# The order of TensorE's products in a step of a gated cross-attention block on eight cores

## The chip, the cores and the metric

The kernel runs on all 8 cores of one Trainium2 chip, the same program on each with 2 of the 16 batch items. The metric is the device time of the slowest core in microseconds. A core has TensorE (PE, with its weight loads as PEld), VectorE (DVE), ScalarE (ACT), GpSimd (POOL) and a sync engine (SP) that issues the DMAs. Each runs its own queue in order; they meet by semaphores.

## The reference

Sizes: 16 items, 256 query tokens of width 128, 1601 context tokens, 16 query heads over 4 key-value heads of width 64; 8 experts with hidden size 512, the top 2 chosen.

```python
Q, K, V = layernorm(x) @ Wq, ctx @ Wk, ctx @ Wv     # heads; rotary on Q and K
scores = Q @ K.T * 64**-0.5 + rel_pos_bias[:, |i - j|]   # clipped at 383
attn = softmax(where(mask, scores, -1e9))
x = x + tanh(g_x) * ((attn @ V) @ Wo)
xt = layernorm(x); p = softmax(xt @ gate.T)
y = sum over top 2 of w_e * (gelu(xt @ w1[e] + b1[e]) @ w2[e] + b2[e])
x = x + tanh(g_f) * y
```

## The kernel before, in words

A core has 8 units (`UNITS`), one for each of its 2 items and 4 key-value heads. A unit holds 4 query heads of 256 tokens, 1024 query columns, and is worked through in 13 steps (`KT`), one for each tile of 128 keys (65 in the last).

The softmax needs the row maximum first. So while unit u is worked through, the maxima of unit u+1 are made: 32 products `chunk(u + 1, i)` (L770), each of 128 queries by 320, 320, 481 or 480 keys (`CHUNKS`), into the two PSUM banks pa0 and pa1 in turn. `PA_STEPS` spreads them: 2 in each of the steps 0 to 3, 4 in each of 4 to 9, none in 10 to 12. VectorE reduces each (L1094 with the position table for those of 320, L1097 for the rest), and a product waits until the one before the last is reduced (`take`, L726). VectorE's `maxima` (L1104) in step 9 and TensorE's `turn_maxima` (L787) in step 10 close the maxima, and a DMA writes them as a row of Q.

Scores of step t+1 are four products of 512 columns: for each half hf a high one (L808, 66 rows) and a low one (L813, 128 rows), into one of two PSUM tiles. In the tiles 0 to 4 (`NEAR` is 5) VectorE adds the position table (L1119). ScalarE takes the exponential (L595) into a ring of 4 buffers E. TensorE multiplies E by the values (`times_v`, L833, float32, two column halves side by side), one step later. GpSimd adds the E tiles up (L461, L466) for the denominator; in unit 7 VectorE takes some of these sums. The sum becomes a denominator by a product with ones in step 4 of the next unit (`denominator`, L849); ScalarE makes its reciprocal (L610, L612), GpSimd multiplies (`normalise`, L491) in step `NORM_STEP`, and TensorE's `out_proj` (L860) in step `OUT_STEP` (11, but 8 in unit 7) adds to the result by way of VectorE's `residual` (L1141).

Beside that, keys and queries of later pairs of units are prepared in rounds (`prep_round`, L734 to L736 on TensorE, six products into the bank mp; L1067, L1068 and L1076 on VectorE). `PREP` puts them at the end of the steps 1 to 8 of unit 0, 4 to 9 and 11 of units 1 and 3, and 5 to 8 of units 2 and 4; units 5 to 7 have none. In unit 0 the rounds of the steps 1 to 3 are "at once": ahead of the value products on TensorE and in the same step on VectorE. All other rounds are worked off by VectorE in the next step, between the reductions of the first two and the last two chunks. `values` (L761) prepares value tiles in a few steps (`V_STEPS`).

TensorE's order in a step is written out by hand (L968 to L1006): for each half high score, chunk, low score; then denominator, output projection, rounds at once; the third chunk; the value products of the step before; the fourth chunk; then rounds and the rest. Step 12 has value products, the first scores of the next unit and no chunks. Behind unit 7 come the experts (`up`, `down`, L896 to L925).

Of the kernel before, what the change touches and what calls it, by code (L numbers as in the profile page):

```python
# [32 lines left out]
NEAR = 5  # L33
# [41 lines left out]
PREP = {(0, r - AHEAD + 1): (1, r) for r in range(AHEAD, ROUNDS)}  # L75
# [8 lines left out]
V_AHEAD, V_FIRST = 2, 6  # L84
V_STEPS = {(2, 9): 0, (2, 10): 1, (2, 12): 2, (3, 0): 3, (3, 1): 4, (3, 2): 5, (3, 12): 6}
CTX_UNIT, FRONT_UNIT = 1, UNITS - 1
NORM_STEP = 6
OUT_STEP = (11,) * (UNITS - 1) + (8,)

W_AFTER = {4: (0, 1), 6: (2,), 7: (3,)}  # L90
# [7 lines left out]
def rows(t):  # L98

    return min(128, S2 - t * 128)  # L100
# [11 lines left out]
def at_once(u, t):  # L112

    return u == 0 and t + 1 < NEAR

def copied(pairs):

    return 32 * pairs - 16

def flamingo_block(nc, x, ctxT, mask, g_x, g_f, wq, wk, wv, wo2, bias_f, bias_far, gateT, w1, b1T, w2, b2,
# [8 lines left out]
    with ctx:  # L131
# [96 lines left out]
        op, mp = bank["op"], bank["mp"]  # L228
        bank.update({f"st{i}": stp[i // 2][:, i % 2 * 512:i % 2 * 512 + 512] for i in range(4)})

        def maxima_bank(v, i):

            return f"st{i % 4}" if v == 0 else f"pa{i % 2}"
# [194 lines left out]
        def _(pool):  # L428
# [53 lines left out]
            def context_low(b, i):  # L482
                k0, n = CTX_PARTS[i]
                pool.wait_ge(s["ctx_hi"], 2 * b + i + 1)
                pool.tensor_tensor(ctx_hl[:, 1, k0:k0 + n], ctx_f[:, k0:k0 + n], ctx_hl[:, 0, k0:k0 + n], ALU.subtract)\
                    .then_inc(s["ctx_lo"], 1)

            def normalise(u):
                pool.wait_ge(s["rden_up"], 2 * u + 2)
                pool.wait_ge(s["o_sb"], u + 1)  # L490
                pool.tensor_tensor(onorm[:, :], oraw[:, :], rden[:, :], ALU.mult).then_inc(s["on_up"], 1)  # L491
# [19 lines left out]
            for u in range(UNITS):  # L511
                for t in range(KT):
# [4 lines left out]
                    if u == CTX_UNIT and t in (2, 3):  # L517
                        context_low(1, t - 2)
                    if u and t == NORM_STEP:
                        normalise(u - 1)  # L520
# [202 lines left out]
        def _(pe):  # L723
            frees = {}

            def take(bk, *read_out):  # L726

                if bk in frees:
                    pe.wait_ge(*frees[bk])
                frees[bk] = read_out  # L730
# [7 lines left out]
            def prep_round(q, r, bk):  # L738

                b, p = divmod(q, 2)  # L740
                if ROUNDS * q + r < ROUNDS + AHEAD:
                    take(bk, s["rope_mul"], ROUNDS * q + r + 1)
                else:
                    take(bk, s["rope_add"], ROUNDS * q + r + 1)
                if r < KROUNDS:
                    n, k0 = min(KC, S2 - r * KC), r * KC
                    half = int(k0 >= CTX_PARTS[1][0])
                    pe.wait_ge(s["ctx_hi"], 2 * b + half + 1)
                    pe.wait_ge(s["ctx_lo"], 2 * b + half + 1)
                    w, m = [wk_hl[:, a, p] for a in range(2)], [ctx_hl[:, a, k0:k0 + n] for a in range(2)]  # L750
                else:
                    n, h = M, r - KROUNDS
                    if q == 1:
                        pe.wait_ge(s["wq1_lo"], 1)
                    w, m = [wq_hl[:, a, p, h] for a in range(2)], [xnT[:, a, b * M:(b + 1) * M] for a in range(2)]
                for i in range(2):
                    c = slice(i * PR, i * PR + PR)
                    last = three(bank[bk][:, i * KC:i * KC + n], w[0][:, c], w[1][:, c], m[0], m[1])
                last.then_inc(s["rope_ps"], 1)
# [10 lines left out]
            def chunk(v, i):  # L770

                g = v % HKV
                if v == 0 and i % (QT * NCH) == 0:
                    pe.wait_ge(s["direct_up"], 3 + i // (QT * NCH))
                if i == 0:
                    if v:
                        pe.wait_ge(s["k1_in"], copied(v // 2 + 1))
                        pe.wait_ge(s["q1_in"], copied(v // 2 + 1))
                    pe.wait_ge(s["row_in"], 32 * max(v // 2 + 1, 2))
                hq, c = divmod(i, NCH)  # L780
                k0, n, _ = CHUNKS[c]
                bk = maxima_bank(v, i)
                take(bk, s["pa_max"], PA * v + i + 1)
                pe.matmul(bank[bk][:, 0:n], Q1[0:MROW + 1, g, hq * 128:(hq + 1) * 128], K1[0:MROW + 1, g, k0:k0 + n],  # L784
                          start=True, stop=True).then_inc(s["pa_ps"], 1)
# [6 lines left out]
            def scores(u, t, hf, high):  # L792

                n, r, g = KT * u + t, rows(t), u % HKV
                first = bool(high) == (t > 0)
                if hf == 0 and first:
                    if n < 2:
                        pe.wait_ge(s["pa_max"], PA)  # L800
                    else:
                        pe.wait_ge(s["e_up"], n - 1)
                cols, k = slice(hf * 512, hf * 512 + 512), slice(t * 128, t * 128 + r)
                o = stp[n % 2][0:r, cols]
                if high:
                    if t == 0 and hf == 0:
                        pe.wait_ge(s["max_in"], 16 * (u + 1))
                    last = pe.matmul(o, K1[0:XROW + 1, g, k], Q1[0:XROW + 1, g, cols], start=first, stop=not first)  # L808
                else:
                    if t == 0 and hf == 0:  # L810
                        pe.wait_ge(s["k2_in"], 64 * (u // 2 + 1))
                        pe.wait_ge(s["q2_in"], 64 * (u // 2 + 1))
                    last = pe.matmul(o, K2[:, g, k], Q2[:, g, cols], start=first, stop=not first)  # L813
                if not first and hf == 1:
                    last.then_inc(s["st_ps"], 1)
                elif not first and t == 0:
                    last.then_inc(s["st_half"], 1)
# [19 lines left out]
            def denominator(u):  # L837

                take("mp", s["rden_up"], 2 * u + 1)
                parts = (u % 2,)  # L840
                if u < UNITS - 1:
                    pe.wait_ge(s["sum_up"], (KT - 1) * (u + 1))
                else:
                    pe.wait_ge(s["sum_up"], (KT - 1) * u + pool_sums(u, KT - 1))
                    pe.wait_ge(s["sum_dve"], len(DVE_SUMS) - 1)
                    parts = (u % 2, (u + 1) % 2)
                for i in parts:
                    for hf in range(2):
                        last = pe.matmul(mp[hf * D:hf * D + D, :], ones[:, 0:D], esum[:, i, hf * 512:hf * 512 + 512],  # L849
                                         start=(i == parts[0]), stop=(i == parts[-1]))  # L850
                last.then_inc(s["den_ps"], 1)
# [114 lines left out]
            for u in range(UNITS):  # L966
                following = u + 1 < UNITS
                for t in range(KT):  # L968

                    chunks = list(range(PA_FROM[t], PA_FROM[t + 1])) if following else []  # L970
                    if t == KT - 1:
                        times_v(u, t - 1)
                    if t + 1 < KT:
                        for hf in range(2):
                            scores(u, t + 1, hf, 1)
                            if hf < len(chunks):
                                chunk(u + 1, chunks[hf])
                            scores(u, t + 1, hf, 0)
                    elif following:
                        first_scores(u + 1)  # L980
                    if t == 4 and u:
                        denominator(u - 1)
                    if t == OUT_STEP[u] and u:
                        out_proj(u - 1)
                    if (u, t) in PREP and at_once(u, t):
                        prep_round(*PREP[u, t], "mp")
                    early = 2 if (u, t) == (0, 4) else 3
                    for i in chunks[2:early]:
                        chunk(u + 1, i)

                    if KT * u + t and t < KT - 1:
                        times_v(*last_step(u, t))
                    for i in chunks[early:]:
                        chunk(u + 1, i)
                    if t == 10 and following:
                        turn_maxima(u + 1)
                    if (u, t) in PREP and not at_once(u, t):
                        prep_round(*PREP[u, t], "mp")
                    if (u, t) == (0, 0):
                        values(0, V_FIRST, "mp")  # L1000
                    if (u, t) in V_STEPS:
                        values(1, V_STEPS[u, t], "mp")
                    if u == FRONT_UNIT and t == 4:
                        turn_tokens(0)
                    if u == FRONT_UNIT and t == 6:
                        gate_logits(0)  # L1006
# [430 lines left out]
```

## Time and profile before

| what | value |
|---|---|
| median of 3 runs | 420.41 us (419.59 to 451.07) |
| the profiled execution | 421.13 us |
| its span, slowest core (core 7) | 419.3 us |
| spans of the eight cores | 413.4 to 419.3 us |
| TensorE busy | 91% |
| VectorE, GpSimd busy | 67%, 67% |
| ScalarE busy | 47% |
| the units 0 to 6 of the attention | about 56 to 324 us |
| unit 7 and its end | about 324 to 364 us |
| experts | to 419.3 us |

A matmul's record has a start and a modelled end, and records overlap; what a product takes on TensorE is read from its start to the start of the next. In the timeline, a row is: start, duration, engine, line, operation, output and inputs, and in brackets the engine's idle time ahead of it and what ended it.

### The profile page before, as it was taken

The numbers are of one execution on the slowest core, as the hardware profiler recorded it, in microseconds if no ns is written. First come the engines' busy times: TensorE is split into PE (matmuls) and PEld (weight loads), VectorE is DVE, ScalarE is ACT, GpSimd is POOL, SyncE is SP. The second block draws the span as 40 slices with busy tenths as digits, with TensorE's granted clock in tenths as the row PEclk, the third lists the DMA queues.
The fourth block names the chain that finished last, engine by engine and source line by source line (L and its number), as shares of the span: only waits on it lengthen the run. The fifth ranks groups of instructions, "written<-read, shape, count | busy, mean of one in ns | idle before, by whom it ended". The sixth has DMA issues, their size and how long they took to land.

```text
span 419.3 us, 5894 instructions; the slowest of 8 cores (413.4 to 419.3 us)
## 1 busy us (share of the span) xinstructions
PE 382.8 (91%) x2016; PEld 175.4 (42%) x2016; DVE 280.9 (67%) x701; ACT 195.2 (47%) x271; POOL 280.8 (67%) x142
## 2 busy tenths in 40 slices
PE   0578879999999999999999999999999979889997
PEld 0354433333334333443442333223233223579996
DVE  6789777877686968386868786774874837523322
ACT  4262333345533543465326343533634576597541
POOL 9174237987999797758777977997799898110000
PEclk9988589999999999999999999999999999999999
DMA  6768900514400360304004506403201010000000
GB/s 154 226 184 201 232 39 2 155 75 116 151 2 1 78 191 0 78 0 152 0 1 91 180 2 175 150 3 114 87 2 50 2 50 2 0 2 2 14 2 13
DMA packets 13525, 31.17 MB, mean 74 GB/s; under 512 B 2052, under 2 KB 3342, under 8 KB 13496
## 3 DMA queue, kind: packets, MB, share of 16 engines
q1 hardware_dynamic: 13496, 30.80, 26.2%
q8 instruction: 16, 0.26, 0.3%
q14 instruction: 13, 0.11, 0.1%
HBM read 22.72 MB, written 0.33 MB: 55 GB/s over the span
## 4 chain that ended last, share of the span: by engine, by line
PE 70%; DVE 11%; ACT 4%; DMA 4%; issue 4%; POOL 4%; SPq 2%; DVEq 0%; POOLq 0%; ACTq 0%
PE op L833 20%; PE pa L784 10%; PE st L808 9%; PE st L813 9%; PE pa L923 6%; PE mp L734 3%; DMA stage<-in_wq 3%; POOL esum L466 2%; PE mp L736 2%; PE mp L849 2%; PE mp L735 2%; DVE junk L1094 2%; DVE pm L1097 2%; PE mp L860 2%; DVE st L1119 2%
## 5 line engine op out<-in xcount | busy, mean ns | idle before, releaser
L466 POOL TENSOR_TENSOR esum<-esum,E 128x1024 f32<-128x1024 f32 (+1 forms) x83 | 195.4, 2354 | 22.8 <-ACT E L595 15.4
L595 ACT ACTIVATE E<-st 128x1024 f32<-128x1024 f32 (+1 forms) x104 | 106.3, 1024 | 161.7 <-PE st L813 92.0
L833 PE MATMUL op<-E,V 128*64 128x512 f32 (+1 forms) x416 | 111.7, 620 | 0.0
L1097 DVE TENSOR_REDUCE pm<-pa 128x1 f32<-128x481 f32 x112 | 70.3, 652 | 17.8 <-PE pa L784 17.6
L808 PE MATMUL st<-Q,K 66*128 66x512 f16 (+1 forms) x208 | 77.3, 382 | 3.2 <-ACT E L595 1.9
L813 PE MATMUL st<-Q,K 128*128 128x512 f16 (+1 forms) x208 | 78.2, 382 | 0.0
L784 PE MATMUL pa<-K,Q 65*128 65x320 f16 x224 | 75.6, 338 | 0.6 <-issue 0.2
L1094 DVE CUSTOM_DVE_ANT_0 junk<-pa,WB 128x320 f32<-128x320 f32 x112 | 54.2, 490 | 19.2 <-PE pa L784 13.8
L1119 DVE SCALAR_TENSOR_TENSOR st<-WB,anyb,st 128x512 f32<-128x512 f32 (+1 forms) x48 | 48.0, 1017 | 16.5 <-PE st L808 15.6
L784 PEld LDWEIGHTS pa<-K,Q 65*128 65x128 f16 x224 | 21.7, 97 | 67.7 <-DVE pm L1094 37.3
L808 PEld LDWEIGHTS st<-Q,K 66*128 66x128 f16 (+1 forms) x208 | 20.6, 99 | 41.8 <-ACT E L595 21.9
L833 PEld LDWEIGHTS op<-E,V 128*64 128x64 f32 (+1 forms) x416 | 21.3, 135 | 31.9 <-issue 27.2
L461 POOL TENSOR_TENSOR esum<-E 128x1024 f32<-128x1024 f32 x8 | 18.9, 2359 | 19.7 <-ACT E L595 19.7
L648 ACT ACTIVATE arena<-st,b_sb 128x256 f32<-128x256 f32 x64 | 25.1, 484 | 14.6 <-PE st L736 14.6
L923 PE MATMUL pa<-arena 128*128 128x128 f32 x256 | 30.9, 275 | 0.0
L813 PEld LDWEIGHTS st<-Q,K 128*128 128x128 f16 (+1 forms) x208 | 20.2, 100 | 24.6 <-issue 5.1
L923 PEld LDWEIGHTS pa<-arena 128*128 128x128 f32 x256 | 29.7, 192 | 0.2
L1261 DVE SCALAR_TENSOR_TENSOR X<-pa,wsel,X 128x128 f32<-128x128 f32 x32 | 9.7, 346 | 25.6 <-PE pa L923 25.6
L449 POOL TENSOR_TENSOR arena<-arena 128x256 f32<-128x256 f32 (+1 forms) x14 | 9.9, 724 | 13.7 <-DVE arena L1062 13.7
L734 PE MATMUL mp<-arena 128*128 128x256 f16 (+2 forms) x56 | 15.2, 278 | 3.7 <-issue 1.7
L734 PE MATMUL st<-xnT,arena 128*128 128x256 f16 x64 | 17.5, 273 | 1.0 <-ACT arena L648 1.0
L473 POOL TENSOR_TENSOR arena<-arena 128x1024 f16<-128x1024 f32 (+1 forms) x8 | 13.8, 1728 | 5.8 <-ACT arena L556 5.8
(158 smaller groups left out, 474.4 us busy)
## 6 DMA issues: line engine op xcount, KB each, us to landing
WB<-bias_rel SPq DMA_DIRECT2D x8, 1536.0 KB, 8.0
K<-arena SPq DMA_DIRECT2D x23, 200.1 KB, 3.9
Q<-arena SPq DMA_DIRECT2D x23, 128.0 KB, 2.4
stage<-in_w SPq DMA_DIRECT2D x4, 512.0 KB, 3.7
arena<-in_w SPq DMA_DIRECT2D x4, 512.0 KB, 6.4
arena<-in_ctxT SPq DMA_DIRECT2D x2, 512.0 KB, 10.2
arena<-in_rope_k SPq DMA_DIRECT2D x2, 512.0 KB, 12.7
stage<-in_wq SPq DMA_DIRECT2D x2, 512.0 KB, 9.7
```

The lines of the kernel that those rows point to most:

```text
L466: pool.tensor_tensor(acc[0:r], acc[0:r], E[0:r, n % ERING, :], ALU.add).then_inc(s["sum_up"], 1)
L595: act.activation(E[0:r, n % ERING, :], stp[n % 2][0:r, :], ACT.Exp).then_inc(s["e_up"], 1)
L648: act.activation(hid[n % HBUF][:, c * M:(c + 1) * M], stp[n % 2][:, c * M:(c + 1) * M], ACT.Gelu, bias=b1_sb[:, e * HC + c:e * HC + c + 1] ...
L734: pe.matmul(o, ah, bh, start=True, stop=False)
L784: pe.matmul(bank[bk][:, 0:n], Q1[0:MROW + 1, g, hq * 128:(hq + 1) * 128], K1[0:MROW + 1, g, k0:k0 + n], start=True, stop=True).then_inc(s[ ...
L808: last = pe.matmul(o, K1[0:XROW + 1, g, k], Q1[0:XROW + 1, g, cols], start=first, stop=not first)
L813: last = pe.matmul(o, K2[:, g, k], Q2[:, g, cols], start=first, stop=not first)
L833: last = pe.matmul(op[hf * D:hf * D + D, :], V[0:r, b, t, g * D:(g + 1) * D], E[0:r, n % ERING, hf * 512:hf * 512 + 512], start=(t == 0), ...
L923: last = pe.matmul(bank[bk][:, j * 128:(j + 1) * 128], hid[n % HBUF][:, t], W2[:, w], start=(c == 0), stop=(c == HC - 1))
L1094: dve.tensor_tensor_reduce(junk[:, i % 2, 0:n], src, WB[v % 2][:, j, a:a + n], 1.0, -3.0e38, ALU.add, ALU.max, pm[:, hq, c:c + 1]).then_in ...
L1097: dve.tensor_reduce(pm[:, hq, c:c + 1], src, AX.X, ALU.max).then_inc(s["pa_max"], 1)
L1119: dve.scalar_tensor_tensor(p3, WB[u % 2][:, j0:j0 + nj, t * 128:t * 128 + w], anyb[:, b:b + 1], p3, ALU.mult, ALU.add).then_inc(s["bias_do ...
```

## The change

TensorE's order in a step becomes: for each half, chunk, then high score, then, where the tile is one of the near ones (t + 1 < 5), the low score; for the far tiles both low scores follow together. The denominator, the rounds at once, the third and the fourth chunk, the output projection, and then the value products follow. GpSimd's normalisation moves from step 6 to step 5.

```diff
-NORM_STEP = 6
+NORM_STEP = 5
...
                     if t + 1 < KT:
+
                         for hf in range(2):
-                            scores(u, t + 1, hf, 1)
                             if hf < len(chunks):
                                 chunk(u + 1, chunks[hf])
-                            scores(u, t + 1, hf, 0)
+                            scores(u, t + 1, hf, 1)
+                            if t + 1 < NEAR:
+                                scores(u, t + 1, hf, 0)
+                        if t + 1 >= NEAR:
+                            for hf in range(2):
+                                scores(u, t + 1, hf, 0)
                     elif following:
                         first_scores(u + 1)
                     if t == 4 and u:
                         denominator(u - 1)
+                    if (u, t) in PREP and at_once(u, t):
+                        prep_round(*PREP[u, t], "mp")
+                    for i in chunks[2:]:
+                        chunk(u + 1, i)
                     if t == OUT_STEP[u] and u:
                         out_proj(u - 1)
-                    if (u, t) in PREP and at_once(u, t):
-                        prep_round(*PREP[u, t], "mp")
-                    early = 2 if (u, t) == (0, 4) else 3
-                    for i in chunks[2:early]:
-                        chunk(u + 1, i)
-
                     if KT * u + t and t < KT - 1:
                         times_v(*last_step(u, t))
-                    for i in chunks[early:]:
-                        chunk(u + 1, i)
                     if t == 10 and following:
                         turn_maxima(u + 1)
```

## Rows read from the trace of the kernel before

**Rows 1.** The page, busy time of each engine over the span.
```profile
PE 382.8 (91%) x2016; PEld 175.4 (42%) x2016; DVE 280.9 (67%) x701; ACT 195.2 (47%) x271; POOL 280.8 (67%) x142
```
**Rows 2.** Waits, 40 to 325 us: engine, tile, line, releaser, us, times, longest.
```profile
PEld pa L784 <- DVE pm L1094: 37.3, 65, 0.8
```
**Rows 3.** Timeline of a step in unit 6, without a round.
```profile
308.54 1.08 PE L833 MATMUL op<-E,V 128*64 128x512 f32 x4
...
309.55 0.38 PE L784 MATMUL pa<-K,Q 65*128 65x480 f16 x1
...
309.77 0.38 PE L808 MATMUL st<-Q,K 66*128 66x512 f16 x1
...
309.97 0.66 DVE L1097 TENSOR_REDUCE pm<-pa 128x1 f32<-128x480 f32 x1 [0.54 <-PE pa L784]
309.99 0.30 PE L784 MATMUL pa<-K,Q 65*128 65x320 f16 x1
...
310.12 0.38 PE L813 MATMUL st<-Q,K 128*128 128x512 f16 x1
...
310.54 0.48 DVE L1094 CUSTOM_DVE_ANT_0 junk<-pa,WB 128x320 f32<-128x320 f32 x1
...
310.68 0.31 PE L784 MATMUL pa<-K,Q 65*128 65x320 f16 x1
...
311.09 0.38 PE L784 MATMUL pa<-K,Q 65*128 65x481 f16 x1
...
311.39 1.08 PE L833 MATMUL op<-E,V 128*64 128x512 f32 x4
```
**Rows 4.** Timeline of a step in unit 3, with a round.
```profile
200.54 0.30 PE L784 MATMUL pa<-K,Q 65*128 65x320 f16 x1
...
201.06 0.49 DVE L1094 CUSTOM_DVE_ANT_0 junk<-pa,WB 128x320 f32<-128x320 f32 x1 [0.33 <-PE pa L784]
...
201.63 0.49 DVE L1094 CUSTOM_DVE_ANT_0 junk<-pa,WB 128x320 f32<-128x320 f32 x1
...
202.84 0.42 DVE L1076 TENSOR_TENSOR arena<-mp,arena 128x256 f32<-128x256 f32 x1
...
203.18 1.21 DVE L1097 TENSOR_REDUCE pm<-pa 128x1 f32<-128x481 f32 x2
...
203.32 0.28 PE L734 MATMUL mp<-arena 128*128 128x256 f16 x1
...
203.99 0.38 PE L808 MATMUL st<-Q,K 66*128 66x512 f16 x1
```
**Rows 5.** Stretches of units 6, 3, 4, 2, 1, 5, 0: length, PE busy, PEclk, DMA.
```profile
302.83:319.30 16.47, 16.47 (x71) 1.00 0.00 1
190.99:212.30 21.31, 21.14 (x107) 1.00 0.15 57
230.67:250.31 19.64, 19.49 (x94) 1.00 0.32 96
148.84:169.32 20.48, 20.32 (x100) 1.00 0.30 93
108.87:130.54 21.67, 21.14 (x107) 1.00 0.15 55
268.18:284.97 16.79, 16.59 (x71) 1.00 0.20 75
69.17:91.76 22.59, 22.30 (x112) 1.00 0.36 106
```
**Rows 6.** Timeline: step 1 of unit 5; normalisations in units 6 and 7; unit 7's projection.
```profile
258.55 0.39 PE L808 MATMUL st<-Q,K 66*128 66x512 f16 x1 [0.19 <-ACT E L595]
...
311.20 1.28 POOL L491 TENSOR_TENSOR oraw<-oraw,rden 128x512 f32<-128x512 f32 x1
...
344.59 2.34 POOL L491 TENSOR_TENSOR oraw<-oraw,rden 128x512 f32<-128x512 f32 x1
...
347.08 1.13 PE L860 MATMUL mp<-wo_sb,oraw 128*128 128x128 f32 x8 [0.40 <-POOL oraw L491]
```

## The prediction

> **What bounds the kernel now.** I read the profile in this order: the engine line of the page, the waits, the timeline of a steady step, and the long stretches cut at the value products. The engine line [rows 1] shows TensorE (PE) busy for 91% of the span, but its records overlap, so this alone doesn't say that it runs at its peak. The waits [rows 2] are the hint: between 40 and 325 us, 65 weight loads of maxima products stood waiting for VectorE's table-maximum (L1094), 37.3 us in all. Most of that is a load waiting under a running matmul, which costs nothing, so the size has to be read from starts of matmuls.
>
> Names: in step t, c0 to c3 are the maxima products of unit u+1 (c0, c1 of 320 columns, c2, c3 of 481 and 480 in every four), h0, h1 the high and l0, l1 the low score products of step t+1 by halves, V the value products of step t-1. VectorE reduces the c's in order; c2 shares its bank with c0, c3 with c1, and next step's c0 and c1 with c2 and c3. "Round" is a preparation round, six products on TensorE at the end of a step, three VectorE operations in the next step between the reductions of c1 and c2.
>
> A steady step without a round [rows 3]: V 308.54, c3 309.55, h0 309.77, c0 309.99, l0 310.12, c1 310.68, c2 311.09, V 311.39. From starts: V takes 1.01, c3 0.22, h0 0.22, c0 0.13 to 0.14, c2 0.30 to 0.31 until V begins (0.21 of columns and 0.10 before a float32 product). The same sum over the whole step is 4x0.22 + 2x0.14 + 0.31 + 1.01 + 0.22 = 2.70, and the period is 2.85. The missing 0.15 is a loop through VectorE: c3 to its reduction 0.42 (309.97), to c0's reduction 0.57 (310.54), to the release of c2 0.55 (311.09), c2 0.30, V 1.01: 2.85. So VectorE sets this step, by a small margin.
>
> A step with rounds [rows 4] has a period of 3.67: h0 at 200.32 (0.22 ahead of c0 at 200.54) and again at 203.99. c0 to its reduction is 0.52 (201.06). Here the loop is: round 0.67 (203.32 to 203.99), h0 0.22, c0 to its reduction 0.52, c0's and c1's reduction 0.99 until the round's operations, these 1.21 (the third starts 202.84 and takes 0.42), release 0.06: 3.67. TensorE's own sum is 2.70 + 0.67 = 3.37. So in these steps the bank "mp", through VectorE, sets the pace, and h0 stands in the loop for nothing.
>
> Rows 5 give the stretch from V of step 4 to V of step 10 (unit 0: from V of step 3): 16.47 us in unit 6 without rounds, 19.64 in unit 4 with four, 21.31 in unit 3 with six. The clock is 1.00 in all of them.
>
> **The change, part by part.**
>
> (1) c0 opens the step. It takes h0's 0.22 out of the round loop, which would fall to 3.45. Nothing is added: the same products run. c0 waits for nothing more than before: its bank is c2's, reduced well before.
>
> (2) c3 stands ahead of V. This costs a cover. Until now c3 came 1.01 + 0.31 behind c2's start, long after c1 was reduced. Now the order is c0, h0, c1, h1, l0, l1, c2, c3, V, and c3 may start when c1's reduction is through: c0 to its reduction 0.52, to c1's 0.57 (201.06 to 201.63 [rows 4]), to the release 0.56, together 1.65 behind c0. TensorE has work for 0.14 + 0.22 + 0.14 + 3x0.22 + 0.21 = 1.37. So it stands 0.28 in every step with four chunks. Then c3 0.31 (now c3 carries the 0.10) and V 1.01: period 2.97 without a round, 2.97 + 0.67 = 3.64 with one. VectorE's own loop of 3.45 lies below that, so TensorE with its wait is what sets the step.
>
> Without a round: +0.12 per step (2.97 for 2.85). With: -0.03 (3.64 for 3.67). The gain of (1) is nearly eaten by (2), and where there was no round to gain on, (2) costs.
>
> By stretches, from V of step 4 to V of step 10: in step 4 c3 moves ahead of V (+0.22, no wait, as the denominator products, as long as V, lie between), five steps of 2.97 follow, a step 10 without chunks of 4x0.22 + 0.10 + 1.01 = 1.99, and 0.67 for each round: 17.06 + 0.67 n. Against [rows 5]:
> units 5 and 6 (n = 0): 17.06 against 16.47, +0.59 each (unit 5 shows 16.79, 0.32 more, an irregular late reduction that I carry over);
> units 4 and 2 (n = 4): 19.74 against 19.64, +0.10 each (unit 2 has 0.8 more on both sides, value preparation behind V);
> units 3 and 1 (n = 6): 21.08 against 21.31, -0.23 each (unit 1 shows 0.36 more once, carried over likewise);
> unit 0: one step more has the new order, and VectorE is late there with table and round operations. 2.97 + (2.97 + 0.17 for a round of 65 columns) + 4x3.64 + 1.99 = 22.66 against 22.59 is +0.1; if VectorE's lateness holds c3 up, +0.4. I take +0.3.
> Sum: 1.18 + 0.20 - 0.46 + 0.3 = +1.2 us.
>
> (3) Steps 0 to 3, with two chunks: the sum and the last product (l1) are where they were; the period was TensorE's own work. There is one gain: in step 1 h0 waits for ScalarE's exponential (258.55, 0.19 of idle [rows 6]). c0, there of 481 columns, 0.21, now runs inside that wait. Units 2, 5 and 6 show it: 3x0.2 = -0.6. It could be nothing if VectorE, which works without a gap there, becomes late.
>
> (4) Both low products together, in steps 4 to 11: same products, l1 starts 3x0.22 + 2x0.14 = 0.94 behind the step's start as before, so the exponential isn't moved. Zero, bounds -0.1 and +0.1 per unit.
>
> (5) The output projection behind the chunks and rounds: step 11 has no chunks, a round ahead of the values is in unit 0 alone, which has no projection, and unit 7 has no chunks at all. The emitted order is the same: zero exactly.
>
> (6) GpSimd's normalisation one step earlier, ahead of the running sum of step 6. The sum operations queued behind it come 1.28 to 2.34 later [rows 6]; a ring of four buffers covers one such operation, and its input, the reciprocal of step 4's denominator, is written a step earlier. In units 1 to 6 the projection comes in step 11, so nothing is won. In unit 7 it comes in step 8, and there TensorE waited 0.40 for it: it ended just before 347.08, having stood behind a sum. Now it comes ahead of that sum, so the projection goes 0.4 earlier and, with it, VectorE's residual, behind which the gate work and last sums of that unit stand up to the denominator. I take -0.4; if GpSimd and VectorE meet on the same ends as before, 0; if the whole tail slides better, -1.0.
> The normalisation takes 1.28 in unit 6 and 2.34 in unit 7 [rows 6], where a VectorE sum of two buffers begins in the same moment.
> By the Trainium skill, "SBUF — State Buffer", section "Who interferes with whom", a GpSimd operation and a VectorE operation with two inputs in SBUF exclude one another, and the later one stands until the other is done. The two lengths in this trace agree with it. By that rule the normalisation would shrink to 1.28 in its new place and the following sum would hold VectorE's last sums of unit 7 for up to 1.1 us; these end ahead of the residual, so the sum stays at -0.4 either way.
>
> No DMA is moved and the sync queue is untouched; the maxima row leaves in step 10 as before.
>
> **Sum.** +1.2 - 0.6 - 0.4 = +0.2 us, rounded up to +0.3 for GpSimd's shift. The profiled execution took 421.13 us (span 419.3), so 421.4 for it; against the median of the runs, 420.41, it is 420.7.
>
> **Rivals.**
> Faster (B): c3 isn't held. If c1's reduction were through in time, a step would be 2.69 without a round and 3.45 with one (VectorE's loop). Units 5 and 6: 0.22 + 5x2.69 + 1.99 = 15.66, -0.8 each; units 3 and 1: 0.22 + 5x3.45 + 2.66 = 20.13, -1.2 each; units 4 and 2: -0.9 each; unit 0: -1. With -1.0 of (3) and (6), -7.8: 412.6 us. For it speaks that c3's wait is a difference of two sums of small numbers; against it, that 0.57 between the two reductions is seen both in a step with rounds and elsewhere as soon as both products are there.
> Slower (A): V now hangs on VectorE in 42 steps, and VectorE isn't punctual: the two irregular late reductions of 0.32 and 0.36 above, and in a round step it has only 0.34 of slack (its second pair ends 203.18 + 1.21 = 204.39, c0's next reduction comes 3.67 behind 201.06, at 204.73). Whenever c0's reduction begins later than 0.52 behind c0, each 0.1 us goes straight into the step; before, V lay between and hid it. With 0.2 more in 42 steps: +8.4 + 0.3, 429.1 us. It decides from the point where V starts more than 1.96 behind c0. For it: the cover of 1.01 is really gone; against: in the timeline the reduction is 0.52 behind its product wherever VectorE is free.
> No effect (C): the steps stay at their periods, because the loops close through VectorE whatever TensorE's order is; only (3) and (6) are left: -1, 419.4 us.
>
> **Numbers.** Forecast 0.62, its own range 419.2 to 422.6; A 0.14 (all sizes from +3 up); B 0.14 (from -3 down); C 0.10. About 2% (8.4 us) is what a measurement of this kernel can tell from no change. A passes it only at its full size (0.04), B hardly (0.03): faster 0.03, same 0.93, slower 0.04. Range for eight in ten: 416.5 to 424.0, which takes in C and the nearer half of A and B.
>
> **What would show it.** In the changed profile: period of V in steps 5 to 9 of unit 6 2.97 (2.85 before), of unit 3 3.64; c2 to c3 0.49 rather than 0.21 in start times; V 1.96 behind c0; stretches of 17.06 and 21.08; h0 of step 1 in unit 5 without a wait; normalisation of unit 6 in front of a sum, and the projection of unit 7 not waiting for it. I am wrong if c3 starts right behind c2 (B), if c0's reduction starts later than 0.52 behind it as a rule (A), or if unit 7 is not shorter.

## The result, and the profile after

The changed kernel took 415.32 us (median of 4 runs) against 420.15 for the kernel before in the same comparison: ratio 0.9868, 95% interval 0.9835 to 0.9901. It is faster by 1.3%, which is clear of noise, though less than the 2% (8.4 us) that the forecast took as the least to be told from no change. Forecast were 420.7 us and a range of 416.5 to 424.0: the time lies below the range. One execution of each kernel (443.50 and 451.07 us) was slow, and the ratios here leave out executions in which half the cores show a lower clock.

The engine line of the page [rows 1] hardly moves, as seen on a span of 413.8 us:
```profile
PE 380.2 (92%) x2016; PEld 175.5 (42%) x2016; DVE 276.3 (67%) x701; ACT 195.3 (47%) x271; POOL 279.0 (67%) x142
```
And the wait that I took as the hint [rows 2] (the line is now L1095) is nearly as long as before, so it says nothing on what was won; it is mostly time under a running matmul:
```profile
PEld pa L784 <- DVE pm L1095: 34.8, 89, 0.8
```
The steps say more. Timeline of the changed kernel in unit 6, without a round, from c0 to the next c0; to be held against [rows 3]:
```profile
303.69 0.31 PE L784 MATMUL pa<-K,Q 65*128 65x320 f16 x1
...
303.83 0.38 PE L808 MATMUL st<-Q,K 66*128 66x512 f16 x1
...
304.05 0.30 PE L784 MATMUL pa<-K,Q 65*128 65x320 f16 x1
...
304.22 0.49 DVE L1095 CUSTOM_DVE_ANT_0 junk<-pa,WB 128x320 f32<-128x320 f32 x1 [0.56 <-PE pa L784]
...
304.63 0.49 DVE L1095 CUSTOM_DVE_ANT_0 junk<-pa,WB 128x320 f32<-128x320 f32 x1
...
304.85 0.72 PE L784 MATMUL pa<-K,Q 65*128 65x481 f16 x2
...
305.18 0.10 PEld L784 LDWEIGHTS pa<-K,Q 65*128 65x128 f16 x1 [0.32 <-DVE pm L1095]
...
305.49 1.08 PE L833 MATMUL op<-E,V 128*64 128x512 f32 x4
...
306.50 0.31 PE L784 MATMUL pa<-K,Q 65*128 65x320 f16 x1
```
c0 to its reduction is 0.53, as forecast. But c1's reduction follows c0's by 0.41, not by 0.57. c3 (its weight load at 305.18) starts 1.49 behind c0, not 1.65, and V 1.80 behind it, not 1.96. The period is 2.81 (2.85 before, 2.97 forecast). c3 still waits, by 0.12 instead of 0.28.

The same in unit 3, with a round; to be held against [rows 4]:
```profile
203.24 0.30 PE L784 MATMUL pa<-K,Q 65*128 65x320 f16 x1
...
203.60 0.30 PE L784 MATMUL pa<-K,Q 65*128 65x320 f16 x1
...
203.76 0.49 DVE L1095 CUSTOM_DVE_ANT_0 junk<-pa,WB 128x320 f32<-128x320 f32 x1 [0.30 <-PE pa L784]
...
204.18 0.48 DVE L1095 CUSTOM_DVE_ANT_0 junk<-pa,WB 128x320 f32<-128x320 f32 x1
...
205.03 0.65 PE L833 MATMUL op<-E,V 128*64 128x512 f32 x2
```
V is 1.79 behind c0; with V's own 1.01 and the round's 0.67 the period is 3.47 (3.67 before, 3.64 forecast).

From here on I cut at the denominator products of step 4 and at V of step 10, since c3 has changed its side of the first V. The forecast's 17.06 and 21.08 count that c3 of step 4; with the 1.32 from the denominator products to V in the kernel before they are 18.38 and 22.40 in this cut. Stretches of the changed kernel for units 6, 4, 3, 5, 2, 1:
```profile
295.52:313.10 17.58, 17.58 (x75) 1.00 0.00 1
224.72:244.93 20.21, 20.21 (x100) 1.00 0.34 99
186.14:207.67 21.53, 21.53 (x111) 1.00 0.20 72
261.26:279.19 17.93, 17.78 (x76) 1.00 0.23 89
144.93:165.80 20.87, 20.87 (x106) 1.00 0.32 95
106.31:128.16 21.85, 21.56 (x112) 1.00 0.19 71
sum 119.97, PE 119.53; mean PE 19.92
```
and of the kernel before, cut alike:
```profile
301.51:319.30 17.79, 17.79 (x76) 1.00 0.00 1
229.35:250.31 20.96, 20.81 (x99) 1.00 0.33 96
189.67:212.30 22.63, 22.46 (x112) 1.00 0.19 70
...
sum 124.28, PE 123.07; mean PE 20.51
```
Six units won 4.3 us. Unit 0, which [rows 5] gives as 22.59, now has 21.93 between the same two V, -0.7. In the units 2, 5 and 6 the step with the wait of [rows 6] went from 2.65 to 2.45 us, -0.6 together. That is 5.6, and the ratio stands for 5.5. These lengths are the same on all eight cores to 0.03 us, in either kernel, so they tell variants apart that the whole time can't.

### The profile page after: what moved, and what is told of

The parts are those of the page before. It is cut to its first block, busy times and chain, and to the rows that moved or that the text cites. A ratio compares the mean times of both kernels' runs of the same rounds, so it can differ in the third digit from the quotient of the medians.

```text
span 413.8 us, 5894 instructions; the slowest of 8 cores (408.2 to 413.8 us)
## 1 busy us (share of the span) xinstructions
PE 380.2 (92%) x2016; PEld 175.5 (42%) x2016; DVE 276.3 (67%) x701; ACT 195.3 (47%) x271; POOL 279.0 (67%) x142
## 4 chain that ended last, share of the span: by engine, by line
PE 80%; DVE 7%; ACT 5%; DMA 4%; issue 2%; SPq 1%; DVEq 0%; ACTq 0%
PE op L833 23%; PE pa L784 12%; PE st L808 10%; PE st L813 10%; PE pa L923 6%; DMA stage<-in_wq 3%; PE mp L734 3%; PE mp L736 2%; PE mp L735 2%; PE mp L849 2%; PE st L784 2%; PE mp L860 2%; PE st L734 1%; DVE st L1120 1%; PE st L735 1%
## 5 line engine op out<-in xcount | busy, mean ns | idle before, releaser
L1098 DVE TENSOR_REDUCE pm<-pa 128x1 f32<-128x481 f32 x112 | 68.5, 651 | 10.0 <-PE pa L784 8.6
L808 PE MATMUL st<-Q,K 66*128 66x512 f16 (+1 forms) x208 | 73.6, 382 | 1.6 <-DMA Q<-mT 0.9
L784 PE MATMUL pa<-K,Q 65*128 65x320 f16 x224 | 73.6, 338 | 1.2 <-DVE pm L1095 0.5
L813 PE MATMUL st<-Q,K 128*128 128x512 f16 (+1 forms) x208 | 67.7, 382 | 0.0
L1095 DVE CUSTOM_DVE_ANT_0 junk<-pa,WB 128x320 f32<-128x320 f32 x112 | 50.8, 488 | 22.4 <-PE pa L784 21.0
L734 PE MATMUL pa<-arena 128*128 128x256 f16 (+1 forms) x14 | 4.7, 342 | 15.4 <-DVE arena L1041 13.1
L734 PE MATMUL mp<-arena 128*128 128x256 f16 (+2 forms) x56 | 15.1, 275 | 2.7 <-issue 1.2
```

The lines of the kernel that those rows point to most:

```text
L734: pe.matmul(o, ah, bh, start=True, stop=False)
L1095: dve.tensor_tensor_reduce(junk[:, i % 2, 0:n], src, WB[v % 2][:, j, a:a + n], 1.0, -3.0e38, ALU.add, ALU.max, pm[:, hq, c:c + 1]).then_in ...
L1098: dve.tensor_reduce(pm[:, hq, c:c + 1], src, AX.X, ALU.max).then_inc(s["pa_max"], 1)
```

## The experiments

The experiments take the order apart: which product opens the step, whether the low products are paired, on which side of V c3 stands. If the parts were independent, each would carry its own gain. If they close loops between two engines (a loop is a chain of waits that comes back to the same product one step later, and its length is the step's period), their effects depend on each other. For the theory I took the shortest distances that the two traces show: c0 or c1 to its reduction 0.52, c2 or c3 to its own 0.42; VectorE needs 0.41 from the start of a table reduction (of c0 and c1) to its next operation, 0.58 from the start of a plain one (of c2 and c3); a bank is free 0.55 behind the start of a table reduction and 0.72 behind that of a plain one; a round takes 0.67 on TensorE and 1.14 on VectorE, its bank is free 1.27 behind VectorE's start. With these I followed each order from step to step until it repeated.

**Low products not paired.**
```diff
                             scores(u, t + 1, hf, 1)
-                            if t + 1 < NEAR:
-                                scores(u, t + 1, hf, 0)
-                        if t + 1 >= NEAR:
-                            for hf in range(2):
-                                scores(u, t + 1, hf, 0)
+                            scores(u, t + 1, hf, 0)
```

> The changed kernel with each low score product back behind its high one in all steps: c0 h0 l0 c1 h1 l1 c2 c3 V. Theory (loops): VectorE can take c1's reduction 0.41 us behind c0's if c1 is there; the 0.57 seen before was the distance of the products. With l0 in between c1 comes 0.58 behind c0, its reduction ends 1.65 behind c0, and V starts 1.96 behind c0: steps of 2.97 without a round and 3.64 with one, as the blind forecast had it. From the denominator to V of step 10: unit 6 18.4, unit 4 21.05, unit 3 22.4 us (changed kernel 17.58, 20.21, 21.53); the whole some 6 us above the changed kernel, 421. Rival (the opening product is the whole gain, pairing the low products does nothing): stretches and time as in the changed kernel, 415.

Measured: 421.23 us, ratio 1.0021 (0.9997 to 1.0046) to the kernel before. Stretches of units 6, 4, 3 on its slowest core, with the sum of the six units:
```profile
299.02:317.43 18.41, 17.75 (x76) 1.00 0.00 1
226.72:247.75 21.03, 20.37 (x100) 1.00 0.34 95
187.29:209.66 22.37, 21.70 (x111) 1.00 0.21 71
...
sum 124.81, PE 120.45; mean PE 20.08
```
The reductions in unit 6, between the two products:
```profile
304.54 0.31 PE L784 MATMUL pa<-K,Q 65*128 65x320 f16 x1
...
305.06 0.49 DVE L1091 CUSTOM_DVE_ANT_0 junk<-pa,WB 128x320 f32<-128x320 f32 x1 [0.72 <-PE pa L784]
...
305.12 0.30 PE L784 MATMUL pa<-K,Q 65*128 65x320 f16 x1
...
305.64 0.49 DVE L1091 CUSTOM_DVE_ANT_0 junk<-pa,WB 128x320 f32<-128x320 f32 x1
```
c1 is 0.58 behind c0, and so are the reductions of each other; V (306.50) is 1.96 behind c0, the steps are 2.98 and 3.64. The theory holds to 0.05 us; the rival, that pairing does nothing, falls. This is the kernel whose time I had forecast: 2.97, 3.64 and about no change. Pairing the low products, which I had priced at zero, makes the whole difference between no change and 1.3%.

**Fourth product behind the values.**
```diff
-                    for i in chunks[2:]:
+                    for i in chunks[2:3]:
                         chunk(u + 1, i)
...
                         times_v(*last_step(u, t))
+                    for i in chunks[3:]:
+                        chunk(u + 1, i)
```

> The changed kernel with the fourth maxima product behind the value products again: c0 h0 c1 h1 l0 l1 c2 V c3. Theory (loops): without a round c1 now waits for c3's reduction, which ends 1.14 behind c3, and the step is 3.26; with a round the step falls to 3.37 to 3.41, as c3 waits for nothing and only TensorE's sum and VectorE's loop are left. Unit 6 19.8, unit 4 20.35, unit 3 21.1 us; the whole about 4 us above the changed kernel, 419.5. Rival (moving c3 ahead only costs its wait of 0.12 a step): all steps 0.12 shorter, 2.70 and 3.45, unit 6 17.0, whole 411.

Measured: 418.04 us, ratio 0.9936 (0.9905 to 0.9967). Stretches of units 6, 4, 3:
```profile
295.61:315.30 19.69, 17.70 (x76) 1.00 0.00 1
222.94:243.25 20.31, 19.91 (x99) 1.00 0.37 99
184.82:205.89 21.07, 21.07 (x111) 1.00 0.28 75
```
As the theory had it, with both signs: unit 6 loses 2.1 us on the changed kernel, unit 3 wins 0.46. In unit 6 c1 now waits for c3's reduction (the idle ahead of it in brackets):
```profile
308.78 0.31 PE L784 MATMUL pa<-K,Q 65*128 65x320 f16 x1 [0.40 <-DVE pm L1100]
```
So moving c3 ahead of V did pay, in steps without a round, for a reason that the forecast hadn't: with c0 and c1 early, c3 behind V would be too close to the next c1.

**First high product ahead of the first maxima product.**
```diff
                         for hf in range(2):
+                            scores(u, t + 1, hf, 1)
                             if hf < len(chunks):
                                 chunk(u + 1, chunks[hf])
-                            scores(u, t + 1, hf, 1)
```

> The changed kernel with the first high product ahead of the first maxima product in every step, low products still paired: h0 c0 h1 c1 l0 l1 c2 c3 V. Theory (loops): c0 comes 0.22 later, so V does: steps of 3.02 and 3.69, unit 6 18.6, unit 4 21.3, unit 3 22.65 us; the whole 7.5 us above the changed kernel, 422.5 to 423. Rival (the opening matters only to the steps with rounds): unit 6 stays at 17.58, unit 3 goes back to 22.6, the whole 418.

Measured: 422.58 us, ratio 1.0052 (1.0028 to 1.0076). Its stretches are 18.67, 21.30 and 22.62 us for units 6, 4 and 3; steps of 3.03 and 3.69. The theory holds; the rival, that the opening counts in round steps only, falls with unit 6.

**Normalisation back in step 6.**
```diff
-NORM_STEP = 5
+NORM_STEP = 6
```

> The changed kernel with GpSimd's normalisation back in step 6 (one line). Theory: it matters in unit 7 alone, by 0.4 us, and only on cores where TensorE's clock stays at its full level there: from denominator to projection of unit 7 12.6 (with the normalisation in step 5 12.0), and 13.6 on the cores whose clock falls, as in both kernels; units 1 to 6 as in the changed kernel; the whole 415 to 416. Rival (the earlier normalisation relieves the ring of exponentials in all units): unit stretches longer by 0.1 or more each, the whole 417 or more.

Measured: 414.91 us, ratio 0.9867 (0.9830 to 0.9904), no difference to the changed kernel's. Its stretches are 17.58, 20.21 and 21.53, so the units 1 to 6 don't feel the normalisation. In unit 7, from denominator to projection, its cores show 12.60 three times, 13.6 four times and 14.97 once. The changed kernel shows 12.03 twice, 13.6 five times and 15.07 once, the kernel before 12.6 four times and 13.6 four times. So the earlier normalisation wins 0.6 where nothing else stands in the way, and nothing elsewhere. What stands in the way is the clock: over that part of unit 7 the mean granted clock is 1.00 on every core with 12.0 or 12.6 us, 0.875 on those with 13.6 and 0.77 on those with about 15. The same 15 us of unit 7 in the changed kernel, as stretches on core 1
```profile
327.00:342.00 15.00, 12.45 (x50) 0.89 0.12 36
```
and on core 3:
```profile
325.80:340.80 15.00, 12.45 (x59) 1.00 0.13 37
```
Both cores wait 2.55 us ahead of the turn of the tokens; behind it, on core 1,
```profile
332.75 0.44 PE L869 MATMUL mp<-ident,arena 128*128 128x128 f32 x2 [2.55 <-ACT rden L610]
...
334.62 1.98 PE L833 MATMUL op<-E,V 128*64 128x512 f32 x4
```
The Trainium skill says of TensorE ("TensorE: Matmul & The Clock Gate", Part 1: The HAM clock gate) that throttled is the default and activity lifts it; the trace agrees in that the fall came behind a wait. Why the same wait leaves the clock up on core 3 no row shows.

**Only the opening, only the pairing, only the fourth product.** Three kernels with one of the three shifts each (normalisation in step 5). Cut to their cores:
```
 opening only, each half:  +chunk  high  low ;  third, V, fourth
 pairing only, each half:   high  chunk ; +both lows ;  third, V, fourth
 fourth only, each half:    high  chunk  low ;  third, +fourth, V
```

> Of the three shifts of TensorE's order only the first: c0 h0 l0 c1 h1 l1 c2 V c3 (normalisation in step 5, and the fourth product behind the values in all steps). Theory (loops): the round step falls to 3.45, VectorE's loop without h0; the step without a round rises to 3.04, since c0 and c1 come sooner after c3 than its reduction allows. Denominator to V of step 10: unit 6 18.7, unit 4 20.3, unit 3 21.45 us. The whole 2 to 3 us above the changed kernel, 417.5 to 418. Rival (the opening product is the whole gain): unit 6 17.6, unit 4 20.2, unit 3 21.5, the whole 415.

> Only the pairing of the low products: h0 c0 h1 c1 l0 l1 c2 V c3 (normalisation in step 5). Theory (loops): 3.04 without a round, 3.50 with one; unit 6 18.7, unit 4 20.55, unit 3 21.7 us; the whole about 419. Rival (order of score products among themselves doesn't matter): as the kernel before, unit 6 17.8, unit 4 20.95, unit 3 22.6.

> Only the fourth product ahead of the values: h0 c0 l0 h1 c1 l1 c2 c3 V (normalisation in step 5). Theory (loops): everything that V's 1.01 hid comes out: 3.19 without a round, 3.86 with one, unit 6 19.5, unit 4 22.15, unit 3 23.5 us; the whole 13 us above the changed kernel, 428. Rival (it costs only the wait of 0.12 a step that the changed kernel shows): unit 6 18.4, unit 3 23.2 at most, the whole 423 to 425.

Stretches of units 6, 4, 3 in us, without a round the step's period:

| order | period, no round | with round | unit 6 | unit 4 | unit 3 |
|---|---|---|---|---|---|
| before | 2.85 | 3.67 | 17.79 | 20.96 | 22.63 |
| opening only | 3.02 | 3.45 | 18.63 | 20.33 | 21.54 |
| pairing only | 3.02 | 3.51 | 18.61 | 20.63 | 21.81 |
| fourth only | 3.20 | 3.86 | 19.50 | 22.12 | 23.46 |
| opening and fourth (lows not paired) | 2.98 | 3.64 | 18.41 | 21.03 | 22.37 |
| pairing and fourth (high first) | 3.03 | 3.69 | 18.67 | 21.30 | 22.62 |
| opening and pairing (fourth behind) | 3.24 | 3.36 | 19.69 | 20.31 | 21.07 |
| all three, the change | 2.81 | 3.47 | 17.58 | 20.21 | 21.53 |

In time the opening alone gave 416.21, 416.89 and 418.10 us, expected at 417.5 to 418 (the median of all its six runs is 420.07), ratio 0.9890 (0.9755 to 1.0024), too wide to tell anything. The fourth product alone gave 428.12 in one run. The pairing alone has no time that can be used (423.28, 460.25 and 469.06 us), but its stretches can: they are the same on all eight cores to 0.03 us. The theory's stretches are met within 0.15 us in all three; the rivals, of one part alone, miss by 0.4 us or more in at least one stretch each. In unit 6 each shift alone costs, between 0.8 and 1.7 us, and each pair of them costs too; only all three together win. "Opening is the whole gain" holds for unit 3 (21.54 against 21.53) and fails in unit 6.

**Second product right behind the first.**
```
 steps 4 to 9:  chunk, +chunk, high, high, low, low, third, fourth, V
```

> The changed kernel with c1 right behind c0 in steps 4 to 9: c0 c1 h0 h1 l0 l1 c2 c3 V. Theory: 0.41 between the two reductions is VectorE's own, so c1 0.22 earlier brings nothing: 2.81 without a round, 3.47 to 3.53 with one, unit 6 17.5, unit 3 21.55 to 21.7 us; the whole 415 to 416. Rival (VectorE's reduction follows its product by 0.52 whatever is queued, so c1's could come 0.14 behind c0's): V 1.68 behind c0, steps 2.70 and 3.4, the whole 411.

Measured: stretches of 17.58, 20.32 and 21.64 us, periods 2.82 and 3.48. c1 came 0.22 earlier, and its reduction still starts 0.42 behind c0's (301.87 and 302.29 in unit 6). In unit 6 nothing moved; in units 3 and 4 one step each is 0.11 longer. So 0.41 is the shortest distance between the two reductions that an earlier product reaches, and the remaining wait of c3 isn't to be had by moving c1. The two times, 417.36 and 422.94, lie too far apart to be read.

**Fourth product behind the values only where VectorE has a round.**
```diff
+                    held = 3 if last_step(u, t) in PREP and not at_once(*last_step(u, t)) else 4
-                    for i in chunks[2:]:
+                    for i in chunks[2:held]:
                         chunk(u + 1, i)
...
                         times_v(*last_step(u, t))
+                    for i in chunks[held:]:
+                        chunk(u + 1, i)
```

> The changed kernel with the fourth product behind the value products in those steps alone in which VectorE works off a round (steps 5 to 9 of the units 0, 1 and 3, 6 to 9 of 2 and 4), ahead of them elsewhere. Theory (loops): there c3's wait of 0.12 is worth more than its cover, as the round keeps TensorE long enough for the reductions: unit 3 21.1 for 21.53, unit 4 19.8 for 20.21, unit 6 unchanged 17.58, five units together -2.1 us; the whole 412.5 to 413.5. Rival (VectorE is the bound in a round step, so nothing moves): unit 3 21.5, the whole 415.

Measured: 413.23 us, ratio 0.9836 (0.9815 to 0.9857). Stretches of units 6, 4, 3:
```profile
291.39:308.97 17.58, 17.58 (x76) 1.00 0.00 1
220.91:240.79 19.88, 19.88 (x99) 1.00 0.34 101
182.78:203.86 21.08, 21.08 (x111) 1.00 0.21 75
...
sum 118.46, PE 118.21; mean PE 19.70
```
Six units have 118.46 us for the change's 119.97, so 1.5 more are won, at the places expected. The two kernels weren't timed side by side, and the intervals of their ratios overlap; the gain rests on the stretches.

**The same, and the turn of the tokens in unit 7 a step later.**
```diff
-                    if u == FRONT_UNIT and t == 4:
+                    if u == FRONT_UNIT and t == 5:
                         turn_tokens(0)
```
(ScalarE's `tokens_out(0)` and VectorE's `turned_low(0, M, 2)` go to step 5 likewise.)

> The same, and in unit 7 the turn of the tokens (with ScalarE's and VectorE's part of it) one step later. Theory: TensorE stands 2.55 us in front of that turn for the bank mp, which ScalarE frees late; one step later the scores and values of the next step run first, the clock doesn't fall on any core, and from denominator to projection unit 7 takes 1.0 to 1.6 us less than 12.0, the whole 411 to 412. Rival (ScalarE's exponentials, held by VectorE's slow token normalisation, are the bound): that stretch stays at 12.0 to 13.6, the whole as in the other kernel of this call.

Measured: 412.21 us, ratio 0.9819 (0.9796 to 0.9842). From denominator to projection unit 7 takes 11.63 us on every one of the eight cores, where the kernel of the last experiment has 12.0, 13.7 and 15.1. TensorE's two waits there are now
```profile
326.07 0.61 PE L808 MATMUL st<-Q,K 66*128 66x512 f16 x2 [1.14 <-ACT E L595]
...
331.30 0.61 PE L876 MATMUL mp<-gate_sb,arena 128*128 128x8 f32 x4 [0.94 <-DVE xnT L1170]
```
and the clock stays up, while the wait of 2.55 us was followed by its fall on two to eight of the eight cores in each of the other profiled executions. Against 12.0 it is only 0.4 less, not the 1.0 to 1.6 expected: these two waits, for the exponential and for VectorE's turned tokens, together 2.08, took the rest. This is the fastest kernel here, 1.8% below the kernel before; that it beats the one above it as a whole is not shown by the two intervals.

## Why the prediction was wrong, step by step

- **What bounds the steps:** right. Both loops of the kernel before, 2.85 and 3.67, were read correctly. The same distances, with 0.41 between two table reductions, give the periods of all ten orders to 0.05 us, eight of them written down before they ran.
- **(1) The opening:** right for the round loop. Alone it gives 3.45, the number forecast. That it makes a step without a round slower while c3 stands behind V (3.02) was not seen.
- **(2) The fourth product ahead of V: the step that failed.** I took the 0.57 between the two reductions of [rows 4] (201.06 to 201.63) as VectorE's own length. There the products were 0.57 apart as well, c0 at 200.54 and c1 at
```profile
201.11 0.30 PE L784 MATMUL pa<-K,Q 65*128 65x320 f16 x1
```
with l0 and h1 between them: VectorE was waiting for the second product, whose reduction starts 0.52 behind it. The forecast defended the 0.57 as seen elsewhere too, as soon as both products are there. That was a misreading. In the step of [rows 3] c1's reduction,
```profile
311.21 0.49 DVE L1094 CUSTOM_DVE_ANT_0 junk<-pa,WB 128x320 f32<-128x320 f32 x1 [0.18 <-DVE pm L1094]
```
is 0.67 behind c0's and 0.53 behind its own product, and the 0.57 ahead of c0's (309.97 to 310.54) is that of c3's plain reduction. Once c1 stands 0.36 behind c0, the table reductions are 0.41 apart, c3 waits 0.12 rather than 0.28, and each of 35 steps (five in each of the units 0 to 6, not the forecast's 42) is 0.16 shorter than forecast. Against the kernel with the low products not paired, whose steps are the forecast ones, that is 5.7 us: 119.97 for 124.81 in six units, 21.93 for 22.80 in unit 0. The forecast's +1.2 us for (1) and (2) together should have been -5.0 (six units -4.3, unit 0 -0.7); the other 0.5 of the difference is in the sums around the wait, as the kernel with the forecast's steps comes to +0.7 and not +1.2.
- **(4) The pairing:** priced at zero, with bounds of 0.1 us per unit, since the last low product stays where it was. True for the scores, but it is also what moves c1 forward, from 0.58 to 0.36 behind c0, and with the 0.57 taken for VectorE's own this seemed to be worth nothing. Undoing it gives 421.23 us.
- **(3) The wait in step 1:** right, 2.65 to 2.45 us in three units, -0.6. In the order with the high product first again that step takes 2.66, so it is c0 inside the wait that wins it.
- **(5)** Nothing in the trace belongs to it.
- **(6) The normalisation:** forecast -0.4 in unit 7. On cores with the full clock it is 12.60 to 12.03, -0.6; on most cores the clock's fall hides it, and the whole time doesn't show it. The operation itself took 1.27 us in its new place (core 1),
```profile
335.73 1.27 POOL L491 TENSOR_TENSOR oraw<-oraw,rden 128x512 f32<-128x512 f32 x1
```
where no VectorE operation with two inputs in SBUF runs beside it; it was 2.34 beside VectorE's sum [rows 6]. Both lengths agree with the Trainium skill ("SBUF — State Buffer", section "Who interferes with whom"), by which such a pair of operations exclude one another.
- **The rivals:** B ("c3 isn't held", 412.6) had the right place and sign; c3 is still held, for 0.12 of the 0.28. A, VectorE unpunctual, isn't seen: c0's reduction starts 0.52 or 0.53 behind c0, and the two irregular steps that the forecast carried over (3.17 in unit 5, 3.80 in unit 1) are the only late ones in these steps of units 1 to 6. C falls with the periods.
- **The range** (416.5 to 424.0) stopped short of the time measured. A wait of 0.28 that is the difference of two sums needed a bound for its largest term, the 0.57. The trace of before had one, in a row of the same timeline as [rows 4] that I had read and not used:
```profile
202.05 0.42 DVE L1067 TENSOR_TENSOR arena<-mp,arena 128x256 f32<-128x256 f32 x1
```
The round's first operation, whose products were long done, starts 0.42 behind c1's reduction at 201.63. That is the length that such a reduction takes from VectorE, and the forecast's own round loop had it inside its 0.99 (0.57 and 0.42).

## What to carry to other kernels

A distance between two starts on one engine is that engine's own length only if the second operation's input was there already; look at when its producer started before using it in a sum for another order. When two in-order queues hand buffers to and fro, single shifts can each cost and still win together, so walk the whole new order through the loops instead of adding up parts. And an order that suits steps with an extra piece of work needn't suit those without: the mixed version was better than either.

## What the runs showed of the hardware

- The attention's stretches in units 1 to 6 repeat to 0.03 us over cores and over kernels with the same order, while the whole time of one kernel spreads by 2 us and more: what varies is the start (the first value products of unit 0 begin anywhere from 56 to 62 us) and the clock.
- A wait of 2.55 us on TensorE cost 1.6 or 3.1 us more on some cores (12.0 against 13.6 and 15.1), by the fall of the clock behind it. With waits of 1.14 and 0.94 us in its place the clock stayed up on all eight, in the one execution profiled.
- A float32 product behind a 16-bit one starts 0.10 us later than the columns ask (0.31 for 0.21), in the steps of every order.
